# Where the low halves of the convolution's taps are made: on VectorE by a subtraction, or on TensorE by a second product and on ScalarE by a cast

### What is the reference?

```
h = relu(einsum('bchw,oc->bohw', x, pw1_w) + pw1_b)
sel = (h * mask)[:, :128]
for i, (ksz, base) in enumerate([(3, dw3), (5, dw5), (7, dw7)]):
    w = base[:k] * (1 + sigmoid(offsets[:, i, 0])) + tanh(offsets[:, i, 1])
    outs.append(depthwise_conv(sel, w, ksz))
x = einsum('bchw,oc->bohw', concat(outs), pw_w) + pw_b + x
...
x = x + einsum('bmhw,cm->bchw', fourier_filter(einsum('bchw,mc->bmhw', x, w_in)), w_out)
```

### What was edited?

The one-hot table `pick` is split in two, one that is nonzero on partitions 0 to 63 (high halves) and one on 64 to 127 (low halves). The eight products of a group become two sets of eight, made one after the other in the same PSUM tile: the high halves after the group's second channel, the low ones after its fourth. ScalarE casts each set to fp16. The subtraction on VectorE is gone, and VectorE only masks.

```diff
             def high_taps(n, k, i):
-                act.wait_ge(v_ready, n * NV + k + 1)
+                act.wait_ge(v_ready, n * (2 * NV) + 2 * k + 1)
                 act.wait_ge(t_ready, n * NV + k + 1)
                 S.copy(vhi[i], v_at).then_inc(v_high, 1)
+
+            def low_taps(n, k):
+                act.wait_ge(v_ready, n * (2 * NV) + 2 * k + 2)
+                act.wait_ge(t_ready, n * NV + k + CV)
+                S.copy(vlo, v_at).then_inc(v_low, 1)
...
                         if s == 1 and (more or i == 0 or g < 2):
                             high_taps(n, jj * 8 + (i * 4 + g + 2), g % 2)
+                        if s == 3 and (more or i == 0 or g < 2):
+                            low_taps(n, jj * 8 + (i * 4 + g + 2))
                     if more or i == 0:
                         side_piece(jj * 2 + (i + 1), 1 - i, g)
 
             def phase_c(n):
                 high_taps(n, 0, 0)
+                low_taps(n, 0)
                 high_taps(n, 1, 1)
+                low_taps(n, 1)
...
-            def low_taps(n, k, i):
-
-                dve.wait_ge(v_high, n * NV + k + 1)
-                dve.wait_ge(t_ready, n * NV + k + CV)
-                V.tensor_tensor(vlo, v_at, vhi[i], ALU.subtract).then_inc(v_low, 1)
...
             def toeplitz(n, k, i):
 
                 dve.wait_ge(conv_ready, n * P + k * VCH + VCH)
+                dve.wait_ge(v_high, n * NV + k + 1)
+                place(i, 0, vhi[i])
                 dve.wait_ge(v_low, n * NV + k + (1 + 1))
-                place(i, 0, vhi[i])
                 place(i, 1, vlo).then_inc(t_ready, 1)
...
-            def taps(n, b):
-
-                pe.wait_ge(v_low, n * NV + b + 1)
+            def taps(n, b, h):
+
+                if h:
+                    pe.wait_ge(v_high, n * NV + b + 1)
+                else:
+                    pe.wait_ge(v_low, n * NV + b + 1)
                 pe.sem_inc(passed["pe"], 1)
                 for s in range(PERIOD):
-                    mm = T.matmul(psv[:, s * VS:s * VS + VCH * GROUPS], k["pick"][:, s, :], wtap[:, bass.ds(b * (VCH * GROUPS), VCH * GROUPS)], start=True, stop=True)
+                    mm = T.matmul(psv[:, s * VS:s * VS + VCH * GROUPS], k["pick"][:, h, s, :], wtap[:, bass.ds(b * (VCH * GROUPS), VCH * GROUPS)], start=True, stop=True)
                 mm.then_inc(v_ready, 1)
...
                         channel(n, jj, i, c)
-                        if c % 4 == 1 and (more or i == 0 or c < 8):
-                            taps(n, jj * (2 * CB // VCH) + (i * (CB // VCH) + c // VCH + 2))
+                        if c % 2 and (more or i == 0 or c < 8):
+                            taps(n, jj * (2 * CB // VCH) + (i * (CB // VCH) + c // VCH + 2), c % 4 // 2)
```

More of the change, by code:

```diff
@@ L520, in _ @@
             act.sem_inc(ha_out, C2)
+            act.sem_inc(v_low, 1)
             act.sem_inc(conv_out, CR)
@@ L682, in _ @@
             dve.sem_inc(xp_out, C2)
-            dve.sem_inc(v_low, 1)
             V.memset(ones[:, :], 1.0).then_inc(setup, 1)
@@ L895, in phase_c @@
                 dve.sem_inc(passed["dve"], 1)
-                low_taps(n, 0, 0)
                 toeplitz(n, 0, 0)
-                low_taps(n, 1, 1)
                 with dve.Fori(0, J4 - 1) as j:
@@ L901, in phase_c @@
                         toeplitz(n, j * 4 + (g + 1), (g + 1) % 2)
-                        low_taps(n, j * 4 + (g + 2), g % 2)
                         if mix:
@@ L907, in phase_c @@
                         toeplitz(n, NV - 3 + g, (g + 1) % 2)
-                    if g < 2:
-                        low_taps(n, NV - 2 + g, g % 2)
                     if mix:
@@ L1277, in phase_c @@
                 pe.wait_ge(fc_dve, n * FD + LOW0)
-                taps(n, 0)
-                taps(n, 1)
+                for b in range(2):
+                    for h in range(2):
+                        taps(n, b, h)
                 pe.wait_ge(fc_dve, n * FD + LOW1)
@@ L1520, in picks @@
     out = [(at[:, None] == (r * PERIOD + (x - s + PAD) % PERIOD).T) for s in range(PERIOD)]
-    return np.stack(out, 1).astype(np.float16)
+    out = np.stack(out, 1)
+    part = (np.arange(P) // (P // 2))[:, None, None]
+    return np.stack([out & (part == h) for h in range(2)], 1).astype(np.float16)
 def kernel(**inputs):
```

### Where does the old version spend its time?

One profiled execution on the slowest core, in us unless ns is written; L12 is line 12 of the kernel. 1 busy time (PEld: TensorE's weight loads), 2 busy tenths in 40 slices (PEclk: granted clock), 3 DMA queues, 4 the chain that ended last, 5 costly groups with the idle time before them and its releaser, 6 DMA issues.

```text
span 4763.8 us, 104735 instructions
## 1 busy us (share of the span) xinstructions
PE 4127.5 (87%) x31008; PEld 2895.1 (61%) x31008; DVE 2859.5 (60%) x5691; ACT 2560.2 (54%) x4265; POOL 1471.2 (31%) x1416
## 2 busy tenths in 40 slices
PE   7789978899788997889978999789997899878973
PEld 4676657666566655666557565665656656566650
DVE  5772479624785257942679427793368823787233
ACT  5674556545565455654656436564466644665520
POOL 1335213351143502344024440334303252123520
PEclk9899989999899998999989999899998999988985
DMA  5369639995499945998569984699747997489948
GB/s 164 118 191 336 232 109 315 321 327 189 136 308 322 329 165 158 317 326 294 168 189 312 324 295 141 212 313 325 268 143 235 308 333 250 128 266 305 337 158 295
DMA packets 869368, 1186.30 MB, mean 249 GB/s; under 512 B 122622, under 2 KB 519343, under 8 KB 869072
## 3 DMA queue, kind: packets, MB, share of 16 engines
q1 hardware_dynamic: 819920, 1144.61, 72.5%
q0 software_dynamic: 49152, 37.87, 3.9%
HBM read 666.27 MB, written 478.15 MB: 240 GB/s over the span
## 4 chain that ended last, share of the span: by engine, by line
PE 55%; DVE 17%; issue 10%; DMA 9%; SPq 4%; ACT 4%; DVEq 1%; ACTq 0%
PE ps L1309 21%; PE ps L1319 9%; DMA conv_out<-work 7%; PE ps L1256 6%; PE ps L1168 5%; DVE work L865 4%; PE ps L1152 3%; DVE yst L890 2%; DVE work L870 2%; ACT side L568 2%; DVE work L716 2%; PE ps L1157 2%; PE ps L1175 2%; PE ps L1164 1%; SPq L320 1%
## 5 line engine op out<-in xcount | busy, mean ns | idle before, releaser
L1256 PE MATMUL ps<-work,arena 128*128 128x384 f16 x3072 | 1067.3, 347 | 119.7 <-DVE work L870 85.7
L922 DVE SCALAR_TENSOR_TENSOR yst<-ps,xr 128x512 f32<-128x512 f32 x512 | 329.9, 686 | 1052.5 <-PE ps L1309 1027.9
L1256 PE MATMUL ps<-work,side 128*128 128x224 f16 x3072 | 824.8, 269 | 91.3 <-ACT side L568 91.3
L471 POOL DMA_DIRECT2D ends<-arena x384 | 209.6, 548 | 2124.1 <-DVE arena L725 1213.6
L1309 PE MATMUL ps<-work,pwh 128*128 128x512 f16 x3072 | 754.6, 382 | 64.8 <-issue 64.8
L595 ACT COPY work<-ps 128x384 f32<-128x384 f32 x1024 | 482.2, 488 | 581.9 <-PE ps L1256 327.8
L1256 PE MATMUL ps<-work,ends 128*128 128x192 f16 x3072 | 780.7, 254 | 0.0
L865 DVE TENSOR_TENSOR work<-work,k_mask 128x2304 f16<-128x2304 f16 x512 | 692.3, 1352 | 4.9 <-PE ps L1256 1.3
L1256 PEld LDWEIGHTS ps<-work,arena 128*128 (+1 forms) x3072 | 445.7, 145 | 244.2 <-issue 216.6
L506 POOL TENSOR_TENSOR work<-work 128x1536 f16<-128x1536 f32 x128 | 396.9, 3100 | 635.3 <-ACT work L620 635.3
L1309 PEld LDWEIGHTS ps<-work,pwh 128*128 128x128 f16 x3072 | 303.6, 104 | 376.6 <-issue 76.3
(11 more groups left out here) (197 smaller groups left out, 6435.2 us busy)
## 6 DMA issues: line engine op xcount, KB each, us to landing
xr<-in_x SPq DMA_DIRECT2D x512, 512.0 KB, 7.3
conv_out<-work SPq DMA_DIRECT2D x1024, 192.0 KB, 4.3
block_out<-yst SPq DMA_DIRECT2D x256, 512.0 KB, 5.9
xr<-block_out SPq DMA_DIRECT2D x256, 512.0 KB, 5.7
out<-yst SPq DMA_DIRECT2D x256, 512.0 KB, 4.4
arena<-conv_out SPq DMA_DIRECT2D x128, 768.0 KB, 8.2
work<-conv_out SPq DMA_DIRECT2D x120, 768.0 KB, 8.0
work<-in_onehot SPq DMA_DIRECT2D x40, 585.0 KB, 4.7
```

Of the source, the lines that this page charges most:

```text
L922: ins = V.scalar_tensor_tensor(out=yst[g][:, h, :], in0=ps[2 * g + h][:, :], scalar=1.0 / (PW1_SCALE * PW_SCALE), in1=xr[s][:, h, :], op0= ...
L1256: return T.matmul(out, lhs, rhs, start=start, stop=stop, skip_group_check=True)
```

### What were the times without the change?

| | before |
|---|---|
| time, median of 3 runs | 4768.18 us |
| profiled execution | 4765.58 us |
| span in its profile | 4763.8 us |
| PE / DVE / ACT / POOL busy | 4127.5 / 2859.5 / 2560.2 / 1471.2 us |
| mean granted TensorE clock | 0.934 |
| products that spread taps (L1272), each group | 8 |
| DVE subtraction (L861) | 256 in 245.2 us |
| chain that ended last | PE 55%, DVE 17%, issue 10%, DMA 9% |

### What was predicted before the run?

It took phase_c to be filled by TensorE's busy and waiting time, with the DMA engines 99% busy. +36 us for later images, about +9 for the first and -1 eight times made +37, rounded down to 4800 us, between 4745 and 4850.

### Did it help?

New time over old: 1.0079, so slower.

The changed kernel takes 4802.26 us in the median of four runs (4798.31 to 4804.87) against 4768.24 us before (4767.47 to 4768.82): ratio 1.0079, 95% interval 1.0066 to 1.0091, slower by 34 us. The span of the profiled execution went from 4763.8 to 4801.6 us.

The account below looks back on a forecast made before the run.

Parts of the forecast that it names:

- +9 us for the first image: First image's phase_c: 10.3 us of products and 5.6 at boundaries, half of it counted, about +9 us.
- +36 for the seven later ones: Later images' phase_c: 10.5 + 5.6 - 7.4 = +8.7 us in 170, half counted, +36 us for seven images.
- The boundary: Block boundaries in phase_c: ScalarE's 0.80 us cast stands ahead of the side copy, 0.8 us more wait each, 5.6 us.
- The products: phase_c, every group: eight more products on TensorE, 0.38 us at full clock, 10.5 us in 27 groups at 0.95.
- VectorE gives back at most the 7.4 us for tables: phase_c, later image: 0.96 us a group off VectorE returns at most the 7.4 us TensorE waits for tables.
- The first table: Start of each image: its first table no longer waits for the subtraction, -1 us, eight times.
- The halving for slack: phase_c sums: half counted, as matmul ends are modelled and TensorE's busy time may be slack; +8.7 becomes +4.4 us.
- The other side, VectorE as the limit: phase_c: VectorE, 92% busy, is the limit; 0.3 us less a group, 4700 us; chance of faster by over 0.2%: 0.25.

### Why the prediction came out right, and where its sum did not

The main cause of the 34 us is the new cast on ScalarE, by its place in ScalarE's order. It stands between TensorE's last product of a block of 16 channels and ScalarE's side copy, for which TensorE waits at each of 56 boundaries. With the side copy put ahead of that cast, and nothing else changed, the kernel took 4751.9 us for 4802.3: 50 us came back, and it was 0.3% faster than the kernel before. So the change is a loss of some 50 us at the boundaries and a gain of some 15 us in all the rest. In the profile of phase_c 16.8 of the 47.8 us that came back were waits of TensorE, and 31.0 were its busy time, as the same products ran at a higher granted clock.

- **The time, 4800 us forecast, 4802.3 measured.** Direction and size held. The parts of the sum did not all: it said +9 us for the first image, +36 for the seven later ones and -8 for their starts, and phase_c grew by 20.6 us in the first image and by 19.8 in the later ones together.
- **The boundary: 0.8 us more wait each, 5.6 us in 170 us of a later image's phase_c.** Held as a step. The wait for the side copy went from 91.3 to 141.2 us over 56 boundaries, 0.89 us each, and from 10.4 to 17.8 us in the stretch of 170 us. An extra copy of this size at the same place in the kernel before made it 60 us slower, and the cast cut to a quarter made the changed kernel 25 us faster. In the sum it was too small: halved with the rest and taken over all images, the step stood for some 26 us where the wait alone grew by 49.9, and the clock behind the waits was not in it.
- **The products: 0.38 us a group, 10.5 us in 170, half of it exposed, the largest term.** Mis-sized. Seven of the eight low products of each group left out of the changed kernel gave 4809.0 us, no gain; with the side copy first as well, the kernel took 4767.1 us for 4751.9, and phase_c 1579.4 us for 1580.0. The same set of products made twice in the kernel before cost 20 us of 97. What the products left free TensorE waited out: its wait for ScalarE's casts of the taps rose from 26.9 to 38.1 us, its clock fell from 0.934 to 0.927, and the DMA engines were busy for 94 to 96% of each later phase_c.
- **VectorE gives back at most the 7.4 us for tables.** Too narrow. The waits for tables fell from 85.7 to 2.4 us in the whole kernel, and with them those for ScalarE's copies out of PSUM, from 33.5 to 2.0 us, which the sum had left standing. A part went into waits before the taps are spread, 18.1 us for VectorE before and 35.3 for ScalarE's casts after.
- **The clock in the first image.** A lower clock behind the waits was not in the prediction. The first image's longer waits (2.2 to 2.6 us for 1.7 to 1.9) were followed by rounds of three products that start 0.67 us apart and not 0.34. That happened at seven of seven boundaries, for one of seven before, and the granted clock of that phase_c fell from 0.98 to 0.93. The first group of a block took 9.1 us there for 6.4 (medians); 0.9 of the 2.7 is wait, 0.4 the second set of products, and four rounds at half clock are 4 x 0.33 = 1.3. With the side copy first that stretch took 173.1 us for 186.5, at 0.97.
- **The first table: -1 us at each start.** Missed. In the first image the first product with the pixels starts at 173.7 us in both kernels. In the second image it is 6.68 us from the first tap product (725.12 us) to the first product with the pixels (731.80), and was 7.00 (703.33 to 710.33). The subtraction is gone, but four sets of products and casts now take turns in one PSUM tile ahead of the first product with the pixels, where two did.
- **The halving for slack.** Only half was counted of the products, of the boundary waits and of what VectorE gives back. It was a guess, and it made up for the errors above: products too dear, boundary waits and VectorE's gain too small, the first image's clock left out. That the total came within 3 us is in good part luck. Two slips in the working are small beside that: 27 times 0.38 us at a clock of 0.95 are 10.8 us and not 10.5, and seven boundaries in 27 groups, scaled to 32, count 8.3 an image where there are seven.
- **The other side, VectorE as the limit (4700 us, a gain of 68).** TensorE did wait for VectorE, but the gain was small: with the side copy ahead of the cast, the change as a whole was worth some 15 us.

### What carries over to other kernels?

Before moving work to an engine with idle time, look at what stands next in that engine's order and who waits for it: 0.8 us a group on ScalarE, which had been idle for 60 us in 170, cost 50 us since it stood ahead of a copy that TensorE waits for. Changing the order of the two is a one-line edit. And a wait's price isn't its length alone: look at the clock granted behind it. Of the time that came back here, less than half had been waiting.

### What did the runs show of the hardware?

- In the first image TensorE went on at half clock behind each of seven waits of 2.2 to 2.6 us in the middle of dense work; behind the waits of 1.7 to 1.9 us of the kernel before it kept its full clock at six of seven boundaries. With the cast cut to a quarter the waits were 2.0 to 2.2 us and the clock fell behind five of seven. Length isn't all: with the side copy first it fell behind one wait of seven, of 1.6 us, and with seven of eight low products left out of that kernel behind four of seven, of 1.5 to 1.9 us.
- Less work on TensorE gave no time and a lower clock: with seven of eight low products left out, the mean granted clock was 0.927 for 0.934 in one kernel and 0.933 for 0.943 in the other.
